# Three gelus of the gate branch z: at the end of the mamba front, or in one block inside the scan

## The diff under test

On ScalarE, chunks 2 and 3 of z are now drained by plain copies, one between the logarithms and one after the table load for exp; the load of the gelu table and three gelus behind the logarithms go. The three gelus, in place in SBUF, stand with a table load on either side ahead of the decay of scan step 10. On TensorE, the wait for the gelu of z moves from ahead of the scan to the output product of chunks 1 to 3.

```diff
+Z_STEP = 10
...
                 for c in range(NCH):
                     act.wait_ge(exp_ok, c + 1)
                     nc.scalar.activation(sp_ln[:, c, :], sp_exp[:, c, :], ACT.Ln, bias=1.0).then_inc(ln_ok, 1)
-                act.preload_act_table_set("gelu_and_others")
-                gelu_copied_z(1)
-                gelu_z(2)
-                gelu_z(3)
+                    if c == 1:
+                        copy_z(2)
                 act.preload_act_table_set("exp_and_others")
+                copy_z(3)
                 act.wait_ge(z_conv, NCH)
                 act.wait_ge(a_neg_ok, 1)
...
+                def rest_of_z():
+                    act.preload_act_table_set("gelu_and_others")
+                    for q in range(1, NCH):
+                        gelu_copied_z(q)
+                    act.preload_act_table_set("exp_and_others")
+
                 def decays(c, n, s):
+                    if s == Z_STEP:
+                        rest_of_z()
                     if c and n == 3:
                         copy_y(c - 1)
...
                 def output(q):
                     pe.wait_ge(y_ok, q + 1)
+                    if q:
+                        pe.wait_ge(z_ok, q)
                     for t in range(q * TPC, (q + 1) * TPC):
...
                 pe.wait_ge(z_conv, NCH)
-                pe.wait_ge(z_ok, 1)
                 pe.wait_ge(diag_ok, 1)
```

## The program it belongs to

```python
xz = jnp.transpose(hidden_states @ W_in, (0, 2, 1))
x, z = jnp.split(xz, 2, axis=1)
A = -jnp.exp(A_log)
x = jax.nn.gelu(_dwconv_same(x, K_x, b_x), approximate=False)
z = jax.nn.gelu(_dwconv_same(z, K_z, b_z), approximate=False)
x_dbl = jnp.einsum('bdl,de->ble', x, W_xproj)
dt, Bm, Cm = jnp.split(x_dbl, [DT_RANK, DT_RANK + D_STATE], axis=-1)
...
delta = jax.nn.softplus(dt + b_dt[None, :, None])
y = _selective_scan(x, delta, A, Bm, Cm, D)      # h = exp(delta*A)*h + delta*B*u;  y = sum over 16 states of C*h, + u*D
y = jnp.transpose(jnp.concatenate([y, z], axis=1), (0, 2, 1))
return y @ W_out
```

## Baseline

| what | value |
|---|---|
| median of 3 runs | 468.43 us (468.13 to 470.91) |
| the profiled execution's own time | 468.8 us |
| its span | 467.0 us |
| TensorE matmul busy | 376.9 us, 81% |
| VectorE busy | 296.1 us, 63% |
| GpSimd busy | 253.3 us, 54% |
| ScalarE busy | 243.7 us, 52% |
| first decay of the scan (L754) begins | 199.4 us |
| last decay of the scan begins | 324.1 us |
| VectorE idle before its 64 recurrences (L1134) | 0.3 us in all |

### Profiler output for the unedited kernel

One profiled execution on the slowest core, in us unless ns is written; L12 is line 12 of the kernel. 1 busy time (PEld: TensorE's weight loads), 2 busy tenths in 40 slices (PEclk: granted clock), 3 DMA queues, 4 the chain that ended last, 5 costly groups with the idle time before them and its releaser, 6 DMA issues. The chain is left out here.

```text
span 467.0 us, 8452 instructions
## 1 busy us (share of the span) xinstructions
PE 376.9 (81%) x2255; PEld 267.4 (57%) x2256; DVE 296.1 (63%) x836; ACT 243.7 (52%) x579; POOL 253.3 (54%) x256
## 2 busy tenths in 40 slices
PE   2889849999993199797978968977899799999940
PEld 2737649999992042232333423432467799899940
DVE  6769104444441868699999999999665144444424
ACT  3343216555552267976767646755644165565520
POOL 5578724455553300479866657887757044554540
PEclk9989959999998579979999997999999899999985
DMA  8613623676752300000000000000014536676708
GB/s 241 191 59 105 216 63 103 181 214 182 202 168 55 140 0 0 0 1 1 0 1 1 1 0 12 19 17 13 23 47 141 190 88 192 188 204 183 204 15 262
DMA packets 38914, 45.82 MB, mean 98 GB/s; under 512 B 6194, under 2 KB 23368, under 8 KB 38880
## 3 DMA queue, kind: packets, MB, share of 16 engines
q1 hardware_dynamic: 34192, 36.94, 28.2%
q0 software_dynamic: 4544, 8.47, 5.1%
q10 hardware_dynamic: 144, 0.00, 0.0%
HBM read 34.82 MB, written 11.49 MB: 99 GB/s over the span
## 5 line engine op out<-in xcount | busy, mean ns | idle before, releaser
L626 ACT ACTIVATE place<-bank,place 128x128 f32<-128x128 f32 x312 | 89.2, 369 | 90.6 <-PE bank L1301 90.6
L475 POOL DMA_INDIRECT back<-slot_y,slot_x x78 | 76.5, 981 | 98.1 <-DVE slot_y L980 83.9
L524 POOL TENSOR_TENSOR place<-place 128x512 f32<-128x512 f32 x64 | 81.1, 1279 | 31.2 <-DVE place L1134 30.1
L1301 PE MATMUL bank<-place 128*128 128x128 f32 x624 | 85.6, 283 | 0.0
L1316 PE MATMUL bank<-wproj,place 128*128 x624 | 84.0, 278 | 0.9 <-ACT place L626 0.9
L1134 DVE TENSOR_TENSOR_SCAN place<-bank,place 128x512 f32<-128x512 f32 x64 | 80.5, 1259 | 0.3 <-ACT bank L754 0.3
L1301 PEld LDWEIGHTS bank<-place 128*128 128x128 f32 x624 | 78.9, 199 | 0.4 <-DVE place L968 0.2
L457 POOL DMA_INDIRECT slots<-rows,slot x64 | 65.8, 1029 | 24.0 <-issue 16.5
L1417 PE MATMUL bank<-place,ident 128*128 128x512 f32 x128 | 70.7, 634 | 9.5 <-POOL place L524 9.3
L1316 PEld LDWEIGHTS bank<-wproj,place 128*128 128x128 f32 x624 | 75.8, 192 | 2.8 <-issue 2.2
L977 DVE TENSOR_TENSOR slot_y<-bank,b_out 128x128 f32<-128x128 f32 x78 | 22.8, 292 | 58.6 <-PE bank L1316 58.6
(11 more groups left out here) (147 smaller groups left out, 438.6 us busy)
## 6 DMA issues: line engine op xcount, KB each, us to landing
place<-in_L_ffn_Wfc_b_dram SPq DMA_DIRECT2D x78, 258.0 KB, 3.6
slot_x<-slots SPq DMA_DIRECT2D x78, 65.0 KB, 2.7
back_sb<-back SPq DMA_DIRECT2D x8, 512.0 KB, 6.4
back<-slot_y,slot_x POOLq DMA_INDIRECT x78, 3.4
slots<-pad_rows SPq DMA_DIRECT2D x16, 65.0 KB, 1.9
xres<-_attn_hidden_states_dram SPq DMA_DIRECT2D x4, 256.0 KB, 3.9
slots<-rows,slot POOLq DMA_INDIRECT x64
out_dram<-xres SPq DMA_DIRECT2D x4, 256.0 KB, 2.4
```

What stands on the lines that cost most here:

```text
L475: pool.indirect_dma_start(out=back_dram[:, :], out_offset=bass.IndirectOffsetOnAxis(ap=slot_x[:, r, ID:ID + 1].bitcast(I32), axis=0), in_= ...
L524: pool.tensor_tensor(seen[:, s % 4, :], state[:, n, :], c_sb[:, s % 4, :], ALU.mult).then_inc(seen_ok, 1)
L626: ins = nc.scalar.activation(slot_h[:, r % NEAR, h, :], bank[FC_BANK[r % NEAR]][:, h * P:(h + 1) * P], ACT.Gelu_apprx_tanh, bias=slot_w[:, ...
L1301: ins = nc.tensor.matmul(bank[FC_BANK[r % NEAR]][:, h * P:(h + 1) * P], slot_w[:, r, h * P:(h + 1) * P], slot_xT[:, r % NEAR, :], start=Tr ...
```

## Expected

VectorE was taken to pace the scan, with ScalarE's decays at most two steps ahead. Terms: -0.8 (front) + 3.5 (stall) + 0.5 (slower steps) = +3.2 us, giving 471.6 us, range 469.6 to 474.0.

## Timing with the edit

New time over old: 1.0076, so slower.

| what | before | after |
|---|---|---|
| median | 468.28 us (8 runs, 467.00 to 470.91) | 472.35 us (8 runs, 470.05 to 474.61) |
| ratio | 1 | 1.0076, 95% interval 1.0046 to 1.0106 |
| span of the profiled execution | 467.0 us | 468.6 us |
| VectorE idle before its 64 recurrences | 0.3 us | 3.4 us |
| ScalarE busy | 243.7 us | 246.0 us |

The kernel became slower by 0.76%, which is 0.0076 x 468.28 = 3.6 us (2.2 to 5.0); the medians alone lie 4.1 us apart, and the ratio with its interval is used from here on. The two profiled spans differ by only 1.6 us; a span also holds the second FFN layer, whose length varies from run to run, so the stages are compared one by one.

A forecast was written before the change was run, and what follows sets the result against it.

The forecast's parts named there:

- VectorE loses 3.5 us at step 10: In the scan: decay 10 ready at 221.5 us, its recurrence before at 217.98; VectorE stands still 3.5 us, not won back.
- The block inside it: On ScalarE from 216.07 us, after the copy of step 9: two table loads and three gelus, 4.7 us.
- the banks of z are drained, and with that the scan starts, 0.8 us earlier: End of the front: two 0.60 us copies replace gelus of 0.72 and 1.25 us, so the scan comes 0.8 us earlier.
- The second table load taken from the front: Front: this 1.28 us load lay beside the broadcasts and VectorE's first products, so its removal was counted as nothing.
- 0.5 us more, because TensorE stops and its clock falls: Scan behind the block: TensorE stops for over 3 us; 0.5 us added for slower steps afterwards.
- the clock term: Scan behind the block: 0.5 us added for slower steps, after the 0.76 granted clock at the scan's head.
- The strongest way to the other side: Front and scan: TensorE spared its low clock, front loads count fully (-0.8 - 1.3 - 0.7), lead leaves +1.5; about 467.1 us.

## Looking back

### Why the prediction came out right, and where its terms did not

The forecast was 471.6 us within 469.6 to 474.0, slower by 3.2 us; measured was 472.35 us and a ratio of 1.0076 (1.0046 to 1.0106), 3.6 us.

The main cause is one stop of VectorE. ScalarE supplies the decay of each scan step, and VectorE, which paces the scan and was busy for all of the stretch around step 10, waits for it. The block of two table loads and three gelus kept ScalarE from making decay 10 for 4.56 us. ScalarE was only 1.1 us ahead, so VectorE stood still for 3.34 us, and the step took 5.14 us instead of 1.71. The same block added to the old front gave the same stop and +2.6 us (1.3 to 3.9); moved to step 26, where ScalarE was ahead by more because VectorE had other work, the stop was 0.76 us and the loss +0.5 us (-0.6 to +1.6).

The step "VectorE loses 3.5 us at step 10" held: that scan step lost 3.43. The block inside it was counted as 4.7 us with three gelus of 0.72 us; it was 4.56, since three gelus in a row took 1.95 us. By the Trainium skill, "ScalarE: Activation LUTs", section "What ACT_TABLE_LOAD costs", an activation with a per-partition bias takes about 280 ns + 0.833 ns per element of a row, and neighbours overlap by about 93 ns, an estimate of 3 x 0.707 - 2 x 0.093 = 1.93 us for the three; the trace agrees with 1.95.

The step "the banks of z are drained, and with that the scan starts, 0.8 us earlier" was right for the drain, 0.80 us, and a little small for the scan's first recurrence, 0.96. With the front changed alone the gain was the same 0.96 us, and the first recurrence still waited for TensorE's broadcast and VectorE's drives. The second table load taken from the front was counted as nothing, and brought next to nothing: with it, in the kernel before, the first decay was already ready 0.10 us ahead of the recurrence.

The step "0.5 us more, because TensorE stops and its clock falls" failed. TensorE did stop, for 3.00 us, but its granted clock stayed at 1.00 in the two windows from 212 to 238 us, and the scan step behind the block took 1.72 us. The low clock at the head of the scan (0.76 before, 0.73 after, between 200 and 212 us) was no precedent for this. With the block moved to step 26 the clock did halve beside it (0.51 between 247 and 254 us), and the four steps behind it took 1.77 to 1.81 us, where they take 1.77 to 1.78 in the kernel before. A loss of about the size put in was seen in a kernel without any block: with the front alone the clock was 0.52 between 243 and 250 us, and one step took 0.46 us longer.

With the measured terms the sum is -0.96 + 3.53 (the scan's lengthening; the block's step is 3.43 of it) = +2.57 us. The forecast's +3.2 was nearer to the measured 3.6 only because it held the clock term that did not come. That is luck. The 1.0 us between 2.57 and 3.6 lies within the interval, and no stage of the traces shows it; it stays open. The traced execution of the changed kernel, 470.40 us, was the second fastest of its eight.

The strongest way to the other side, 467.1 us by a full count of both front loads and a lead that hides most of the block, failed on both: the front gave 0.96 us and the lead was 1.1 us. Nor did the earlier start spare TensorE its low clock at the head of the scan, which was 0.73 after and 0.76 before.

### What to carry to other kernels

Work that was moved onto an engine with spare time, inside a loop that another engine paces, cost its length less the lead that the engine had at that place, not zero. Spare share and lead are different things: ScalarE was busy for 8.09 of 13.00 us there, yet led by 1.1 us. It has only two decay banks, and in the kernel before it stood still for 17.8 us, ahead of 19 decays, until a recurrence had read one of them. So look in the timeline for a place where the pacing engine has a stretch of other work ahead of it; at step 26 the lead was 4.56 - 0.84 = 3.7 us, which turned a stop of 3.34 us into 0.76. Even there the change won nothing in the traces: the front gave 0.96 us, and the scan took 0.96 us more.

### What the runs showed of the hardware that was not expected

A switch of tables cost its load and nothing that can be seen beside it: in the kernel after, ScalarE's copy ended at 215.67 us, the load at 215.68 took 1.28, and the first gelu began at 216.98, 0.02 us behind it; with the gelus left out, two loads back to back and the decay behind them began 1.29 us apart. The Trainium skill, "ScalarE: Activation LUTs", section "What ACT_TABLE_LOAD costs", puts a switch at about 1.28 us for the load and about 1.38 us for a drain, 2.66 us in all; the block by that would be an estimate of 2 x 2.66 + 1.95 = 7.3 us, and it measured 4.56. The load's time agrees, the drain does not show here, and the measurement decides.

TensorE's clock after a stop was not alike in two places of one trace. Behind the block, after 3.00 us of idle time, its first broadcast took 0.39 us and the next 0.38. At the head of the scan, after 1.92 us of idle time, the broadcasts began at 0.38 to 0.39 and went to 0.60 within the next two microseconds. In TensorE's timeline of the kernel after:

```profile
198.01 0.59 PE L1404 MATMUL bank<-parts,pick 96*128 96x512 bf16 x2 [1.92 <-ACT rows L662]
198.44 0.38 PE L1411 MATMUL bank<-parts,pick 96*128 96x512 bf16 x1
199.24 0.39 PE L1404 MATMUL bank<-parts,pick 96*128 96x512 bf16 x1 [0.42 <-DVE place L1099]
199.51 0.60 PE L1411 MATMUL bank<-parts,pick 96*128 96x512 bf16 x1
...
221.50 0.39 PE L1411 MATMUL bank<-parts,pick 96*128 96x512 bf16 x1 [3.00 <-ACT place L767]
221.72 0.38 PE L1404 MATMUL bank<-parts,pick 96*128 96x512 bf16 x1
```

Two other traces say the same. With the front alone the granted clock was 0.52 between 243 and 250 us, beside stops of TensorE of 1.08 and 1.69 us; the kernel before had stops of 1.08 and 1.69 us at the same steps, and its clock stayed at 1.00 between 243 and 254 us. In these traces the length of the last idle time alone does not tell which level follows.
